# Expert stage: the channel gate applied to the table of expert outputs on GpSimd, and the output products copied from PSUM by ScalarE

## The edit

GpSimd multiplies the gate of a batch into a copy of `key_out` (two buffers), before the first chunk for batches 0 and 1, and after the second chunk of batches 0 and 1 for batches 2 and 3. `output` multiplies by that copy. ScalarE copies the products of `output` from PSUM to `yg`, after `spread_b` of the next chunk and before its first `take_similar` or `gelu`; `gate_output` on VectorE is gone.

```diff
+        key_out = [sb(f"x_key_out{i}", [P, EB, C]) for i in range(2)]
...
             @block.gpsimd
             def _(pool):
+                def gate_keys(b):
+                    if b >= 2:
+                        pool.wait_ge(y_made, 2 * (b - 1))
+                    nc.gpsimd.tensor_tensor(key_out[b % 2][:, :, :], k.key_out[:, :, :], bcast(k.gate[:, b, :], 1, EB),
+                                            ALU.mult).then_inc(key_ready, 1)
+
+                for b in range(2):
+                    gate_keys(b)
                 for w in range(NCH):
                     pool.wait_ge(yg_ready, w + 1)
                     x = k.X[:, w * R:(w + 1) * R, :]
                     nc.gpsimd.tensor_tensor(x, x, yg[:, :, :], ALU.add).then_inc(x_ready, 1)
+                    if w % 2 and w // 2 + 2 < B:
+                        gate_keys(w // 2 + 2)
...
+                def take_output(w):
+                    act.wait_ge(y_made, w + 1)
+                    if w:
+                        act.wait_ge(x_ready, w)
+                    y = k.psum[:, Y_BANK * CH:(Y_BANK + 2) * CH].rearrange("p (q x) -> p q x", q=2)[:, :, 0:2 * C]
+                    nc.scalar.activation(yg[:, :, :].rearrange("p (j q) c -> p q j c", j=2),
+                                         y.rearrange("p q (j c) -> p q j c", c=C), ACT.Copy).then_inc(yg_ready, 1)
...
                         spread_b(w + 1)
+                        take_output(w)
                         for m in range(DOTS):
                             if w + 3 < NCH and m < R:
                                 take_similar(w + 3, m)
                             gelu(w + 1, m)
                         if w + 4 < NCH:
                             scale_input(w + 4)
+                take_output(NCH - 1)
...
-                    if w:
-                        gate_output(w - 1)
                     if more:
                         add_best(w + 1)
                     gates(w, range(0, BANKS // 2))
...
-                gate_output(NCH - 1)
...
                 def output(w):
                     pe.wait_ge(g_made, BANKS * (w + 1))
+                    pe.wait_ge(key_ready, w * CH // T + 1)
...
-                                                       gel[w % 2][half, b, j * P:(j + 1) * P], k.key_out[half, b, :],
+                                                       gel[w % 2][half, b, j * P:(j + 1) * P], key_out[w * CH // T % 2][half, b, :],
```

More of the change, by code:

```diff
@@ L1727, in experts @@
         x_ready = sem("x_x_ready")
+        key_ready = sem("x_key_ready")
         stored = sem("x_stored")
@@ L1929, in gates @@
                                                        op1=ALU.mult).then_inc(g_made, 1)
-                def gate_output(w):
-                    dve.wait_ge(y_made, w + 1)
-                    if w:
[L1934 to L1939, removed]
                 def split_ids(w):
```

## The computation

```python
gb = (2 * (gb >= 0) - 1) * jnp.maximum(jnp.abs(gb), 0.25)
...
w_down = key_in[idx]
w_up = key_out[idx]
o = jnp.einsum('bnd,bnhkd->bnhk', inputs, w_down)
o = jax.nn.gelu(o, approximate=False) * jax.nn.softmax(scores, axis=-1)
return jnp.einsum('bnhk,bnhkd->bnd', o, w_up)
...
x = x + gb * _L1_ffn_ref(h, ...)
```

## Baseline

| | before |
|---|---|
| time, median of 3 runs | 1723.07 us |
| profiled execution: its own time | 1720.66 us |
| profiled execution: span of the trace | 1718.6 us |
| mean granted TensorE clock | 0.877 |
| TensorE matmul busy | 1356.1 us (79%) |
| VectorE busy | 1301.3 us (76%) |
| ScalarE busy | 903.9 us (53%) |
| GpSimd busy | 500.0 us (29%) |

### Profiler output for the unedited kernel

The page is one execution under the profiler, slowest core; times in us unless marked ns, Lnnn a source line. Parts: engine busy times, 40 slices in busy tenths (PEclk is TensorE's granted clock), DMA queues, the critical chain, the costliest instruction groups (busy, mean ns, idle before and its releaser), DMA issues. The chain is left out here.

```text
span 1718.6 us, 45993 instructions
## 1 busy us (share of the span) xinstructions
PE 1356.1 (79%) x18566; PEld 664.2 (39%) x18566; DVE 1301.3 (76%) x4265; ACT 903.9 (53%) x1662; POOL 500.0 (29%) x932
## 2 busy tenths in 40 slices
PE   4568998888888888889889989998453776667775
PEld 3323333233333333323333333333223555546665
DVE  1277776886887778678777777872599999999991
ACT  2127677657766766666776676677331331223220
POOL 3314334444444544343442243132300000000000
PEclk8559999999999999999999999999675776777776
DMA  6433113112300221220141023000000000000000
GB/s 154 133 114 115 60 50 125 44 42 82 101 29 30 98 92 35 84 84 30 33 136 57 29 90 106 29 30 2 1 1 3 10 3 10 10 9 10 3 9 16
DMA packets 76449, 90.22 MB, mean 52 GB/s; under 512 B 9149, under 2 KB 56582, under 8 KB 75790
## 3 DMA queue, kind: packets, MB, share of 16 engines
q1 hardware_dynamic: 71770, 84.86, 15.6%
q10 hardware_dynamic: 4468, 2.43, 0.5%
HBM read 46.62 MB, written 39.86 MB: 50 GB/s over the span
## 5 line engine op out<-in xcount | busy, mean ns | idle before, releaser
L1120 ACT ACTIVATE probs<-psum 128x512 f32<-128x512 f32 x1152 | 621.9, 596 | 286.3 <-PE psum L1370 283.4
L957 DVE TENSOR_REDUCE neg_two<-psum 128x2 f32<-128x1024 f32 (+3 forms) x480 | 495.7, 1078 | 165.2 <-PE psum L1327 164.5
L1370 PE MATMUL psum<-qop,kop 112*128 112x512 bf16 (+7 forms) x1536 | 359.7, 335 | 13.1 <-ACT probs L1120 12.8
L880 POOL TENSOR_SCALAR_AFFINE_SELECT probs<-probs 128x256 f32<-128x256 f32 (+1 forms) x640 | 230.1, 367 | 379.7 <-ACT probs L1120 366.6
L1390 PE MATMUL psum<-probs,vop 128*32 128x512 f32 (+3 forms) x3072 | 315.8, 506 | 4.1 <-ACT out_sb L1127 3.5
L957 DVE TENSOR_REDUCE neg_max<-psum 128x2 f32<-128x768 f32 (+3 forms) x224 | 194.1, 915 | 104.2 <-PE psum L1327 103.5
L1327 PE MATMUL psum<-kop,qop 48*128 48x512 bf16 (+3 forms) x1536 | 184.7, 341 | 39.4 <-DVE Y L999 17.6
L2058 PE MATMUL psum<-x_wts,x_hot_a 64*64 64x16 f16 x8192 | 112.6, 193 | 118.0 <-issue 100.4
L1370 PEld LDWEIGHTS psum<-qop,kop 112*128 112x128 bf16 (+1 forms) x1536 | 108.8, 98 | 241.4 <-ACT probs L1120 159.4
L1315 PE MATMUL psum<-mask_a,ident 128*128 128x128 bf16 x1024 | 107.4, 226 | 82.6 <-DVE neg_two L957 42.7
L2058 PEld LDWEIGHTS psum<-x_wts,x_hot_a 64*64 64x64 f16 x8192 | 106.4, 143 | 127.0 <-issue 107.9
(11 more groups left out here) (223 smaller groups left out, 1602.4 us busy)
## 6 DMA issues: line engine op xcount, KB each, us to landing
q_products<-p_parts SPq DMA_DIRECT2D x28, 384.0 KB, 3.2
k_products<-p_parts SPq DMA_DIRECT2D x28, 384.0 KB, 3.7
qop<-q_products SPq DMA_DIRECT2D x64, 144.0 KB
kop<-k_products SPq DMA_DIRECT2D x62, 144.0 KB
qop<-q_products SPq DMA_DIRECT2D x64, 96.0 KB
kop<-k_products SPq DMA_DIRECT2D x62, 96.0 KB
q_products<-p_parts SPq DMA_DIRECT2D x14, 256.0 KB, 3.4
k_products<-p_parts SPq DMA_DIRECT2D x14, 256.0 KB, 3.8
```

Of the source, the lines that this page charges most:

```text
L880: nc.gpsimd.affine_select(out=block_of, in_=block_of, compare_op=ALU.is_ge, fill=0.0, base=0, pattern=[[0, block_of.shape[1]], [1, P]], ch ...
L957: ins = nc.vector.tensor_reduce(dst, ring_pair(job)[:, :, at:at + len(pairs) * w] .rearrange("p b (i k) -> p b i k", k=w), AX.X, ALU.max, ...
L1120: nc.scalar.activation(probs[:, n % PBUF, :], score[n % SCORES], ACT.Exp, scale=float(DH) ** -0.5).then_inc(exped, 1)
L1370: last = nc.tensor.matmul(score[n % SCORES][:, at:at + wide], kop[quad % OPS][rows, place(h), key * P:(key + 1) * P], qop[quad % OPS][rows ...
```

## Expected

Two paths of nearly equal length, through ScalarE and TensorE or staying on VectorE, were taken to bound the expert stage. Terms 2.7 - 1.2 + 0.9 = +2.4 us gave 1725 us, no measurable change, range 1716 to 1734.

## Timing with the edit

The kernel now needs 0.61% more time.

The changed kernel takes 1730.83 us (median of 8 runs, 1726.57 to 1739.33) against 1722.49 us for the kernel before in the same runs (8, 1717.62 to 1724.57). The ratio is 1.0061, interval 1.0043 to 1.0078: slower by 0.6%, some 10 us (8.3 us between the medians). The profiled execution took 1729.94 us, its span is 1728.2 us (1718.6 before). VectorE's busy time grew from 1301.3 to 1311.5 us although an operation was taken from it, and GpSimd's from 500.0 to 542.3 us; the mean granted clock stayed at 0.877.

What follows compares the result with a forecast made beforehand.

Steps and rivals of the forecast that it cites:

- Two paths of nearly equal length bound the stage: Expert stage: first turns run through ScalarE, gelu and TensorE back to VectorE; turns making chunks 5 and 6 stay on VectorE.
- GpSimd's later table passes lie in its idle time and count for nothing: GpSimd's multiplies for batches 2 and 3, about 7.2 us each, fall in its idle time; counted as nothing.
- each pass holds VectorE up for its whole length, up to 27 us, 15 of them to show: GpSimd passes beside VectorE's f16 tables: two passes, seven additions cost up to 27 us, 1740 us; slower by over 0.5%: 0.14.
- ScalarE's copy costs its 0.60 us in four turns and half of that in the fifth, +2.7 us: Copy between spread and first copy of similarities: four turns at +0.60, +0.3 in the fifth where ScalarE's path just overtakes.
- VectorE gives back 0.59 us in each turn that ends on it: Gate pass leaves VectorE in the turns making chunks 5 and 6: 2 x 0.59 = 1.2 us back.
- The last turn loses 0.9 us to gelu's table load: Last turn: copy waits for output products, so copy and table load (0.60 + 1.28) come after; first gelu about 0.9 us later.

## Review

### Why the prediction came near in time and missed the causes

Two costs made the kernel 0.61% slower (ratio 1.0061, interval 1.0043 to 1.0078), and each was shown by adding it alone to the kernel before: GpSimd's two later table passes, which stop VectorE for 4.33 us each while it makes the one-hot tables (alone +0.53%, 1.0034 to 1.0073), and ScalarE's copy in front of the gelus (alone +0.29%, 1.0014 to 1.0043). With all GpSimd work of the turns held until VectorE's tables were done the kernel was still 0.31% slower than before; with the copy moved behind the gelus as well it was level (0.9988, 0.9966 to 1.0010), and with the copy left and TensorE's wait filled with matmuls that nothing reads it was 0.18% faster (0.9982, 0.9967 to 0.9996). That the copy costs more than its length because it lengthens TensorE's wait, and the clock then falls, fits all traces but is not isolated: the clock also fell without the copy, in three of five turns of the kernel before, and no run filled the wait there. The two costs alone sum to 0.82%; that they overlap, as a turn ends on the longer of two paths, fits turn 1 of the changed kernel, where VectorE's tables end at 1417.47 us and TensorE's dots at 1417.05, though the intervals would allow a plain sum.

The forecast was 1725 us, no measurable change, from a sum of +2.4 us; measured were 1730.83 us, inside the range of 1716 to 1734 but a slow-down clear of noise. That the time lies inside is owed to the width of the range: of the two costs that made it, the sum had one at nothing and the other by its length alone. Point by point:

- *Two paths of nearly equal length bound the stage.* It held: in the changed kernel's chain turns 0 and 2 run through ScalarE and TensorE, turns 1, 3, 4 and 5 through VectorE's tables. It fits that either cost alone is enough for a loss, and that taking away one of them brings back only part.
- *GpSimd's later table passes lie in its idle time and count for nothing.* This step failed. The first two passes, ahead of the first chunk, did cost nothing: from GpSimd's last operation before them to the first `find_best` it took 25.8 us in both kernels. At the later two GpSimd was idle, but VectorE was in its f16 tables, and the two do not run side by side: a pass that takes 4.5 us undisturbed lengthened VectorE's work by 4.33 us, in two turns, and each of seven additions, of about 1.27 us undisturbed, by 0.96 us. In all VectorE's table multiplies grew from 36.0 to 51.3 us. The addition ran beside other work before: VectorE's own gate pass released it, when the tables were long done; ScalarE's copy releases it while they are made. The Trainium skill, SBUF — State Buffer, section Who interferes with whom, has GpSimd contend with VectorE's two-port modes and with its operations that have two inputs in SBUF, and says of the two-port modes: "Whoever issues first gets the shared pair for the whole instruction". The traces agree on the whole instruction: with the pass started 0.27 us ahead of the one-hot operations, the first of those took 4.75 us instead of 0.42. On who goes first they agree only in part: an addition that started within a run of one-hot operations took 5.5 us, as it waited for the whole run, also for twelve operations that started after it.
- *As a rival: each pass holds VectorE up for its whole length, up to 27 us, 15 of them to show.* The mechanism was right and its size too large. The 7.2 us per pass were scaled from an addition that had itself been waiting (1.98 us beside VectorE, 1.26 us alone); the undisturbed pass took 4.5 us. 15.3 us were lost on VectorE, and the kernel lost 8.3 us between the medians, the copy's share included.
- *ScalarE's copy costs its 0.60 us in four turns and half of that in the fifth, +2.7 us.* The copy took 0.57 us, and by its length the term was about right: with the copy in the chain and the wait filled, the five turns took 53.5 to 54.0 us, with the copy behind the gelus the four turns at the full clock 52.8 to 53.7. But the copy cost more than its length: moving it behind the gelus brought back 8 us between the medians (0.43% by the two ratios), and alone it cost about 5 us, with an interval of 2.4 to 7.4 whose lower end is near the term. What the term lacked is, as far as the traces show, TensorE's clock. The copy lengthens TensorE's wait before the dots (2.26 us in turn 1 of the changed kernel, 0.86 us with the wait filled), and the stretch from ScalarE's spread to the last dot, 13.44 us at a granted clock of 1.00 (2.4 GHz), took 14.3 to 16.1 us in the four turns where part of it ran at 1.2 GHz. The Trainium skill, TensorE: Matmul & The Clock Gate, section What's actually happening, says that the lower clock is the default and that activity releases the throttle; the filled wait agrees, with 1.00 in five stretches of five.
- *VectorE gives back 0.59 us in each turn that ends on it.* The pass is gone, but those turns grew by 0.3 to 0.4 us: 0.96 us of stall by the addition less the pass.
- *The last turn loses 0.9 us to gelu's table load.* This step held: the dots of that turn took 8.18 us instead of 7.31. From the last `find_best` to the last addition the kernel was nevertheless 0.3 us faster in its trace, since the sums and the output behind took 26.28 and 9.46 us instead of 27.66 and 10.32, at granted clocks of 0.59 and 0.77 instead of 0.58 and 0.70; whether that is chance was not tested.

What stays open: how much of the 0.61% each cost makes in the changed kernel itself, and how much of the copy's cost goes through the clock. The kernel with the table passes alone held back lies 4 us below the changed one, with intervals that overlap at their ends; holding the additions back too moved nothing that could be measured.

### What to carry to other kernels

An engine that shows no work in a stretch is not free to use: ask what its neighbour runs at that moment, and release GpSimd's passes on the end of work like VectorE's f16 tables here, not on the data alone. When an operation is put into a chain, look at what the engine behind it does meanwhile: here a copy of half a microsecond in front of TensorE's dots cost about 5 us, and filling TensorE's wait made the kernel 0.5% faster. With two paths of nearly equal length a cure is judged only when both are cured.

### What the runs showed of the hardware

GpSimd and VectorE excluded each other by whole instructions: for f16 TENSOR_SCALAR (one operation 4.75 us instead of 0.42 behind a table pass) and for f16 TENSOR_TENSOR (two operations 9.78 us instead of 4.49, beside an addition and a table pass). A run of VectorE's operations without a gap went ahead of GpSimd's addition as a whole (5.53 us for an addition of 1.27). Beside MAX8 and FIND_INDEX8 a table pass took its 4.55 us and they took what they always do (32 MAX8 3.06 us, before 3.07). A stall counts as busy time: VectorE's grew from 1301.3 to 1311.5 us, so it is seen in durations and not in waits.

TensorE's clock fell in all 18 turns, over eight traces, in which the engine had waited 1.69 us or longer between its first dot and its second similarities, in 3 of 8 with a wait of 1.14 to 1.50 us, and in none of 14 with 1.08 us or less. With the wait filled by matmuls it stayed at 1.00 in five turns of five.
